# Four-layer graph network: unchanged rows read straight from x, slots found in a table of single values, and the dense steps spread over five stages from combine 0 on

## The diff under test

- Dense chunks are loaded straight from x by whichever stage works on them; `c0b` is added in SBUF, by GpSimd, one step ahead (a third add for each dense step). Gather 0 no longer reads, adds and stores all of x. It adds `c0b` to its gathered source rows and stores them by edge slot in T2.
- The slot of each node lies in a table of its own, SLOT, one value for each node, set to -1 in setup. 196 indirect scatters of 128 single values fill it (26 in masks, 54 in the softmax of layer 0, 116 in combine 0), and 196 indirect gathers read it for the source nodes in combine 0. From these, seven small operations of VectorE make the indices for gathers 1 to 3. Combine 0 no longer scatters whole rows, and T2 has no 129th column.
- The 199 ticks of the dense pipeline before its tail are spread: gather 0 none, combine 0 38, gather 1 44, combine 1 44, gather 2 48, relations 25. Before, the four stages from gather 1 on had 49 each.
- Gather stages have four buffers for the rows of each side where there were two.
- In combine 0, as in gather 2, ScalarE scales the dense rows and VectorE multiplies by `g2b`.

```diff
+SLOTS_IN_MASKS, SLOTS_BEFORE_C = 26, 80
 LAG = 6
+NX = 5
...
-    T2 = dram("T2", (EP + NDC * CH, F + 1))
+    T2 = dram("T2", (2 * EP, F))
     T3 = dram("T3", (EP + NDC * CH, F))
+    SLOT = dram("SLOT", (N, 1))
...
-    X = [sb(f"X{i}", [P, G, F + 1], F32) for i in range(4)]
+    X = [sb(f"X{i}", [P, G, F], F32) for i in range(NX)]
...
+    FLAG, IDX3 = GDST[:, :].bitcast(F32), SRC
...
+            sp.wait_ge(none, 1)
+            sp.dma_start(SLOT.rearrange("(p n) a -> p (n a)", n=800), HT[0:125, 0:800]).then_inc(st0, 16)
...
+            pool.memset(HT[0:125, 0:800], -1.0).then_inc(none, 1)
...
+    SPREAD = {"a0": 0, "c0": 38, "a1": 44, "c1": 44, "a2": 48, "r": 25}
+    FIRST, END = -1, NDC + LAG + 2
+    BEGIN, _t = {}, FIRST
+    for _ph in ("a0", "c0", "a1", "c1", "a2", "r"):
+        BEGIN[_ph] = _t
+        _t += SPREAD[_ph]
+
+    def ticks(ph, c):
+
+        if ph not in SPREAD:
+            return []
+        if c == NCH:
+            return list(range(BEGIN["r"] + SPREAD["r"], END))
+        n = SPREAD[ph]
+        return list(range(BEGIN[ph] + c * n // NCH, BEGIN[ph] + (c + 1) * n // NCH))
+
+    def stage_of(t):
+
+        return [ph for ph in BEGIN if BEGIN[ph] <= t][-1]
+
+    BY_ACT = {t: stage_of(t) not in ("a0", "a1") for t in range(FIRST, END)}
+    SHARED = {t: stage_of(t) in ("c1", "r") for t in range(FIRST, END)}
+    ADDS = {t: "dve" if stage_of(t) == "a0" else "pool" for t in range(FIRST, END)}
+
+    def at(t, lag):
+
+        d = t - lag
+        return 0 <= d < NDC, d, d % 4, d // 4
+
+    def count(mode, lag, t):
+
+        return sum(1 for u in range(FIRST, t + 1) if mode[u] and at(u, lag)[0])
...
+        for lag in ((-1, -2) if t == FIRST else (-2,)):
+            ok, d, s, q = at(t, lag)
             if ok:
-                sync_wait(sp, d_x3, d - 3)
-                sp.dma_start(X[s][:, :, :].rearrange("p g f -> p (g f)"),
-                             T2[bass.ds(d * CH + EP, CH), :].rearrange("(p g) f -> p (g f)", g=G)).then_inc(d_ld[s], 16)
+                at_least(sp, d_x3, d - NX + 1)
+                rows = min(CH, N - d * CH)
+                sp.dma_start(X[d % NX][0:rows // G, :, :].rearrange("p g f -> p (g f)"),
+                             x[d * CH:d * CH + rows, :].rearrange("(p g) f -> p (g f)", g=G)).then_inc(d_ld[d % NX], 16)
...
+        if ADDS[t] == "dve":
+            dense_adds(dve, t)
+
+    def dense_adds(eng, t):
+
+        okn, dn, sn, qn = at(t, -1)
+        ok1, d1, s1, q1 = at(t, 1)
+        ok5, d5, s5, q5 = at(t, 5)
+        if okn:
+            xn = X[dn % NX][:, :, :]
+            eng.wait_ge(d_ld[dn % NX], (dn // NX) * 16 + 16)
+            eng.tensor_tensor(xn, xn, wide(c0b[:, :]), ALU.add).then_inc(d_x1, 1)
         if ok1:
 
+            eng.wait_ge(d_u, d1 + 1)
+            x1 = X[d1 % NX][:, :, :]
+            eng.tensor_tensor(x1, x1, wide(be2b[:, :]), ALU.add).then_inc(d_xb, 1)
         if ok5:
 
+            eng.wait_ge(d_x3st[s5], q5 * 16 + 16)
+            eng.wait_ge(d_u3, d5 + 1)
             x3 = X3[s5][:, :, :]
+            eng.tensor_tensor(x3, x3, U3[s5 % 2][:, :, :], ALU.add).then_inc(d_xh, 1)
...
-        SR = [take(G * SW).rearrange("p (g f) -> p g f", f=SW) for _ in range(2)]
-        DR = [take(G * SW).rearrange("p (g f) -> p g f", f=SW) for _ in range(2)]
+        NB = 4
+        SR = [take(CH).rearrange("p (g f) -> p g f", f=F) for _ in range(NB)]
+        DR = [take(CH).rearrange("p (g f) -> p g f", f=F) for _ in range(NB)]
...
-                        if first:
-                            for i in range(3):
-                                sp.dma_start(X[i][:, :, 0:F], x[i * CH:(i + 1) * CH, :].rearrange("(p g) f -> p g f", g=G)).then_inc(x_ld[i], 16)
...
-                        for i in range(4):
-
-                            sync_wait(sp, x_add, c * 4 + (i + 1))
-                            sp.dma_start(T2[bass.ds((c * 4 + i) * CH + EP, CH), :].rearrange("(p g) f -> p (g f)", g=G),
-                                         X[i][:, :, :].rearrange("p g f -> p (g f)")).then_inc(x_st[i], 16)
-                        sync_wait(sp, d_ldr[b], (q + 1) * 64)
-                        sp.dma_start(D0[bass.ds(c * CH, CH), :].rearrange("(g p) f -> p g f", p=P), DR[b][:, :, :]).then_inc(st_d0[b], 16)
...
+                def store_first(c):
+
+                    sp.wait_ge(d_ldr[c % NB], times(c, 4))
+                    sp.dma_start(D0[c * CH:(c + 1) * CH, :].rearrange("(g p) f -> p g f", p=P), DR[c % NB]).then_inc(st_d0[c % NB], 16)
+                    sp.wait_ge(s_x1, c + 1)
+                    sp.dma_start(T2[EP + c * CH:EP + (c + 1) * CH, :].rearrange("(g p) f -> p g f", p=P), SR[c % NB]).then_inc(st_s0[c % NB], 16)
...
-                        dve.scalar_tensor_tensor(IT[:, 0:4], SR[b][:, :, F], 0.0, SRCF[:, bass.ds(c * G, G)],
-                                                 ALU.is_lt, ALU.mult).then_inc(fl, 1)
...
-                        last = dve.tensor_tensor(IDX2[:, bass.ds(c * G, G)], IT[:, 0:4], SR[b][:, :, F], ALU.add)
...
+                        dve.tensor_tensor(SR[b], SR[b], wide(c0b[:, :]), ALU.add).then_inc(s_x1, 1)
...
+    slots_stored, slots_found = lasting("slots_stored"), lasting("slots_found")
+
+    def slot_scatter(pool, i):
+
+        pool.indirect_dma_start(out=SLOT, out_offset=bass.IndirectOffsetOnAxis(ap=ENDO[:, i:i + 1], axis=0),
+                                in_=SLOTF[:, i:i + 1], in_offset=None, bounds_check=N - 1,
+                                oob_is_err=False).then_inc(slots_stored, 16)
+
+    def slot_gather(pool, i):
+
+        pool.indirect_dma_start(out=FLAG[:, i:i + 1], out_offset=None, in_=SLOT,
+                                in_offset=bass.IndirectOffsetOnAxis(ap=SRC[:, i:i + 1], axis=0)).then_inc(slots_found, 16)
...
+                for i in range(0, SLOTS_IN_MASKS):
+                    slot_scatter(pool, i)
...
+                    for i in range(SLOTS_IN_MASKS, SLOTS_BEFORE_C):
+                        slot_scatter(pool, i)
...
-                    dve.tensor_copy(NEW[b][:, :, F], SLOTF[:, bass.ds(c * G, G)]).then_inc(fl, 1)
-                    dve.tensor_tensor(NEW[b][:, :, 0:F], BK[2 + b][:, :].rearrange("p (g f) -> p g f", g=G),
-                                      OLD[b][:, :, 0:F], ALU.add).then_inc(nw, 1)
+                    dve.tensor_tensor(NEW[b], BK[2 + b][:, :].rearrange("p (g f) -> p g f", g=G),
+                                      OLD[b], ALU.add).then_inc(nw, 1)
...
+                    dve.tensor_copy(NMR[:, :], SRC[:, :]).then_inc(ix, 1)
+                    dve.tensor_scalar(MEAN[:, :], SLOTF[:, :], EP + 1.0, None, ALU.add).then_inc(ix, 1)
+                    dve.wait_ge(ix, 2)
+                    dve.tensor_scalar(NMR[:, :], NMR[:, :], EP + 1.0, None, ALU.add).then_inc(ix, 1)
+                    dve.wait_ge(slots_found, 16 * NT)
+                    dve.wait_ge(ix, 3)
+                    dve.scalar_tensor_tensor(MEAN[:, :], FLAG, 0.0, MEAN[:, :], ALU.is_lt, ALU.mult).then_inc(ix, 1)
+                    dve.scalar_tensor_tensor(NMR[:, :], FLAG, 0.0, NMR[:, :], ALU.is_lt, ALU.mult).then_inc(ix, 1)
+                    dve.wait_ge(ix, 5)
+                    dve.tensor_tensor(IDX2[:, :], MEAN[:, :], FLAG, ALU.add).then_inc(ix, 1)
+                    dve.tensor_tensor(IDX3[:, :], NMR[:, :], FLAG, ALU.add).then_inc(ix, 1)
+                    dve.wait_ge(ix, 7)
...
-                                out=T2[:, :], out_offset=bass.IndirectOffsetOnAxis(ap=ENDN[:, c * G + g:c * G + g + 1], axis=0),
-                                in_=NEW[b][:, g, :], in_offset=None, bounds_check=EP + N - 1, oob_is_err=False).then_inc(sc[b], 16)
...
+                jobs = NT - SLOTS_BEFORE_C + NT
+
+                def body(k, j):
+                    c = k * 4 + j
+                    for t in ticks(ph, c):
+                        dense_pool(pool, t)
+                    if l == 0:
+                        for n in range(c * jobs // NCH, (c + 1) * jobs // NCH):
+                            i = n + SLOTS_BEFORE_C - NT
+                            if i < 0:
+                                slot_scatter(pool, NT + i)
+                            else:
+                                if i == 0:
+                                    pool.wait_ge(slots_stored, 16 * NT)
+                                slot_gather(pool, i)
...
-    phase_a(1, 0)
+    phase_a(1)
```

More of the change, by code:

```diff
@@ L433, in dense_sp, with wide @@
-    def dense_sp(sp, ph, j, k):
-        ok, d, s, q = at(ph, j, LAG + 1, k)
+    def wide(row):
+        return row.unsqueeze(1).broadcast_to([P, G, F])
+    def dense_sp(sp, t):
+        ok, d, s, q = at(t, LAG + 1)
         if ok:
-            sync_wait(sp, d_out, d + 1)
-            if isinstance(d, int) and d == NDC - 1:
+            sp.wait_ge(d_out, d + 1)
+            if d == NDC - 1:
                 rows = N - d * CH
@@ L466, in program @@
[L466 to L486, removed]
+            sp.wait_ge(d_x3, d + 1)
@@ L488, in rstd2, with dense_dve, dense_dve_first @@
```

(140 more changed lines are left out.)

508 lines of the change are left out of this document (202 added, 306 removed).

## What the kernel has to compute

```python
h = jnp.maximum(_layernorm(x), 0.0)
x = x + elu(gat(h, edge_index, W, att_src, att_dst) + bias)       # layer 0
h = jnp.maximum(_layernorm(x), 0.0)
x = x + edge_attention(h, edge_index, edge_attr_64)               # layer 1
h = jnp.maximum(_layernorm(x), 0.0)
x = x + layernorm(relation_sum(h) + h) * gamma + beta             # layer 2
h = jnp.maximum(_layernorm(x), 0.0)
x = x + relu(ln_gamma * layernorm(gat_mean(h)) + ln_beta)         # layer 3
```

## Baseline

| | before |
|---|---|
| median of 3 runs | 4085.0 us (4075.63 to 4087.62) |
| profiled execution: its time, and its span | 4076.11 us, 4074.3 us |
| VectorE busy | 3092.8 us, 76% |
| TensorE busy | 2843.5 us, 70% |
| GpSimd busy | 2532.5 us, 62% |
| ScalarE busy | 2272.0 us, 56% |
| DMA | 741.12 MB, 182 GB/s over the span |

### Its profile

How to read it: one execution, slowest core, us unless ns; L and a number is a source line. 1 busy time by engine, 2 the same in 40 slices (tenths; PEclk the granted TensorE clock), 3 DMA queues, 4 the chain that set the end, 5 groups by cost and what they waited for, 6 DMA issues and landing times. The chain is left out here.

```text
span 4074.3 us, 48161 instructions
## 1 busy us (share of the span) xinstructions
PE 2843.5 (70%) x8712; PEld 1346.9 (33%) x8712; DVE 3092.8 (76%) x11838; ACT 2272.0 (56%) x6945; POOL 2532.5 (62%) x2318
## 2 busy tenths in 40 slices
PE   1656561553798983666677776888888599469997
PEld 1222220211343431333344443444444333134443
DVE  3444435665699996999999998999999633479997
ACT  0222220211687871999888885777777655223333
POOL 1777760666555650666677774777777577247786
PEclk7888885555899996889777777999999799789998
DMA  2999982876444542777644453555555255379997
GB/s 77 270 270 278 276 258 97 193 186 162 130 136 131 146 133 76 211 214 214 200 143 145 148 149 107 164 162 159 156 163 164 89 161 160 104 242 324 330 322 228
DMA packets 742417, 741.12 MB, mean 182 GB/s; under 512 B 98065, under 2 KB 530610, under 8 KB 742116
## 3 DMA queue, kind: packets, MB, share of 16 engines
q1 hardware_dynamic: 698212, 650.88, 53.3%
q0 software_dynamic: 43904, 87.17, 8.9%
HBM read 486.78 MB, written 254.11 MB: 182 GB/s over the span
## 5 line engine op out<-in xcount | busy, mean ns | idle before, releaser
L712 PE MATMUL Q<-WW,U3T 128*128 128x256 f32 x1568 | 490.9, 467 | 0.0
L778 POOL DMA_INDIRECT ARENA<-T,IDX x392 | 391.2, 998 | 125.7 <-issue 106.0
L609 POOL TENSOR_TENSOR X<-X,be2b 128x512 f32<-128x512 f32 x196 | 235.2, 1200 | 297.9 <-ACT UU L679 211.1
L712 PEld LDWEIGHTS Q<-WW,U3T 128*128 128x128 f32 x1568 | 341.7, 229 | 152.4 <-issue 100.6
L892 DVE TENSOR_TENSOR X<-X,c0b 128x512 f32<-128x512 f32 x196 | 136.1, 695 | 304.3 <-DMA X<-in_x_dram 302.7
L646 ACT ACTIVATE U<-X,SMnm,SMr 128x128 f32<-128x128 f32 x784 | 321.1, 482 | 63.2 <-DVE SMnm L534 63.2
L1544 POOL DMA_INDIRECT T<-ARENA,ENDN x196 | 197.9, 1010 | 217.8 <-DVE ARENA L1486 163.6
L987 PE MATMUL BK<-ARENA,CC 128*128 128x512 f32 x392 | 243.2, 705 | 78.4 <-ACT ARENA L927 78.4
L906 DVE BATCH_NORM_STATS2 STS<-ARENA 128x6 f32<-128x128 f32 x784 | 169.3, 278 | 167.5 <-DMA ARENA<-T,IDX 167.5
L1717 PE MATMUL BK<-ARENA,W2T 128*128 128x512 f32 x392 | 223.9, 678 | 102.0 <-DVE ARENA L1835 102.0
L778 POOL DMA_INDIRECT ARENA<-in_x_dram,SRC x196 | 203.8, 1040 | 145.0 <-POOLq L98 77.4
(11 more groups left out here) (268 smaller groups left out, 7979.3 us busy)
## 6 DMA issues: line engine op xcount, KB each, us to landing
ARENA<-AL SPq DMA_DIRECT2D x296, 256.0 KB
T<-X SPq DMA_DIRECT2D x196, 258.0 KB, 3.7
ARENA<-T SPq DMA_DIRECT2D x196, 258.0 KB, 3.3
X<-T SPq DMA_DIRECT2D x196, 258.0 KB, 3.9
T<-X SPq DMA_DIRECT2D x196, 256.0 KB, 3.4
X<-in_x_dram SPq DMA_DIRECT2D x195, 256.0 KB, 5.9
out_dram<-O SPq DMA_DIRECT2D x195, 256.0 KB, 3.1
T<-ARENA SPq DMA_DIRECT2D x98, 258.0 KB
```

The source lines that it names most:

```text
L609: pool.tensor_tensor(x, x, be2b[:, :].unsqueeze(1).broadcast_to([P, G, F]), ALU.add).then_inc(d_xb, 1)
L712: last = te.matmul(Q[:, g, :], U3T[s5 % 2][:, g * P:(g + 1) * P], WW3[:, :], start=False, stop=g % 2 == 1)
L778: pool.indirect_dma_start(out=SR[b][:, g, :], out_offset=None, in_=source, in_offset=bass.IndirectOffsetOnAxis(ap=index[:, c * G + g:c * G ...
```

## On the chip

The edit cost 5.7% of the run time.

The change made the kernel slower: 4312.42 us (median, 4309.53 to 4391.86), where the kernel before took 4080.32 us beside it. The ratio is 1.0568, 95% interval 1.0536 to 1.0600. I had forecast 4155 us, with a range up to 4215.

The account below looks back on a forecast made before the run. GpSimd was taken to pace gather 0 and combine 0, VectorE gather 1, combine 1 and relations. Terms -15 + 20 + 241 - 42 - 30 + 5 - 105 = +74 us on 4085 gave about 4159; predicted 4155, between 4030 and 4215.

Parts of the forecast that it names:

- the third add: GpSimd's extra add in each dense step, priced at 1.27 us in gather 2 and counted among combine 0's three adds.
- near the limit in gather 2: Gather 2 keeps 48 dense steps; GpSimd's added 1.27 us brings it near a chunk's 9.1 us there: +5 us.
- gather 1 to lose five dense steps: Gather 1, paced by VectorE, loses 5 of 49 dense steps at about 7.4 us and the flag work: -42 us.
- combine 1 to lose five: Combine 1, paced by VectorE, loses 5 dense steps at about 5 us and its slot column: -30 us.
- The price of a single-value transfer: 392 single-value transfers replace 196 row scatters; each, still 128 indices, is priced at 1.25 us like the gathers.
- The rival: A single-value transfer costs under 1.0 us, VectorE paces combine 0 at about 440 us, total about 4035; chance of faster 0.31.
- Combine 0 was forecast at about 562 us (+241): In combine 0 GpSimd paces: 312 transfers, 390 us, plus 38 dense steps with three adds, 148 us; 545 with ends; +241.
- VectorE's own 415 us: In combine 0 VectorE needs 180 + 38 x 6.2 = 415 us, below GpSimd's 538 us.
- The overrun before combine 0: Eighty transfers go into the 112 us between gather 0 and combine 0 and overrun their two blocks: +20 us.
- gather 0 stays paced by GpSimd's issue: Gather 0: GpSimd still issues 392 gathers, about 490 of 521 us; only its waits and longer issues go: -15 us.
- relations -94 for -105: The relations stage loses 24 dense steps, taken at 4.4 us each because VectorE's chain through TensorE then shows: -105 us.

## Afterwards

### Why the prediction was wrong

The stages named here run one after the other: gather stages fetch the rows of the edges of a layer, combine stages sum them by target, relations is layer 2; dense steps, for all 100,000 nodes, are interleaved with them. Below, u is layer 2's sum for the dense rows before its layernorm, x3 are the dense rows that come out of layer 2, and the small operation is VectorE's on 128x4 elements that makes the negative mean of x3.

The forecast was the right way, slower, and a third of the size: +74 us for +232.

**Main cause of the outcome: the add of `elu(bias)` that GpSimd now does in each dense step, and during which VectorE's operations with two inputs in SBUF stand still.** With that one add left out, everything else kept, the kernel took 4119.59 us, ratio 1.0137 (1.0104 to 1.0170) instead of 1.0568: within 2% of the kernel before. So the add is worth about 4.3 of the 5.7 per cent (1.0568 / 1.0137 = 1.0425, some 175 us; the profiled spans differ by 189). Before, VectorE did it in gather 0, where it was busy 210 of 521 us and GpSimd paced the stage; taking it away there, with the load and the store of all of x, gave back 25 us in all. By stages the add cost 114 us in gather 1, 33 in combine 1, 32 in combine 0, 11 in relations and 2 in gather 2.

**The step that failed: the third add was priced on GpSimd only.** The prediction counted 1.27 us of GpSimd for each step, in combine 0 and near the limit in gather 2, and nothing where VectorE paces. It took gather 1 to lose five dense steps at 7.4 us (-42 us, measured +33) and combine 1 to lose five at 5 us (-30, measured +2). GpSimd had room in both stages (busy 349 of 548 and 289 of 400 us), but its adds hold up VectorE. In gather 1 the small operation took 1084 ns for 142, and that for x3 870 ns for 650. Of the 44 small operations the 31 that overlapped an add each ended within 0.04 us of its end, and the 13 that met none took 0.14 us. The statistics, with one input, kept 273 ns. With the add left out gather 1 took 448 us, 81 less than before, combine 1 30 less, gather 2 3 less and relations 105 less; the forecast for these four was -42, -30, +5 and -105. So the terms fit where the add is gone, and gather 1 gains more because GpSimd's other two adds no longer meet the operation for x3 (347 ns; at 650 ns the kernel before already paid for such meetings). The reverse trial agrees: when VectorE, busy 542 of 548 us, took over all three adds in gather 1 (3 x 0.68 us for each step), the stage became 61 us shorter.

The Trainium skill says so, on the page "SBUF — State Buffer", section "Who interferes with whom": a VectorE instruction with two SBUF inputs contends with a GpSimd instruction that reads SBUF, and one with at most one SBUF input outside the two-port modes doesn't. The trace agrees on both: 1084 for 142 ns, and 273 for 275 ns for the statistics. It also names `tensor_scalar` among those that can enter a two-port mode; the `tensor_scalar` of combine 0 took 925 ns for 486 here, and 493 ns in the kernel that has no dense step, and so no add of GpSimd, in that stage.

**The price of a single-value transfer was about right.** It was taken as 1.25 us, like the gather of a whole row, and measured 1.28 for a gather and 1.39 for a scatter on average. The rival, that a value costs less than 1.0 us, is refuted: with 4 bytes behind an address or 512, GpSimd's time for 128 addresses was the same.

**Combine 0 was forecast at about 562 us (+241) and took 602.** The reason given, GpSimd alone, was half of the truth. The forecast put the next limit, VectorE's own 415 us, far below; in fact without any transfer the stage still took 561 us, with VectorE busy 448 of 540 us. There the dense step and the edge chunk form a loop: ScalarE waits for the mean of u from VectorE, and VectorE waits for the ELU that ScalarE does behind all the dense work. A turn took 13.9 us, 2.6 of it two table loads, since exponential and square root alternate. With no exponential and no transfers the stage took 492 us, with only one of the two left out 561 and 565. The prediction added up busy times and never followed a value from engine to engine. The third add, which the forecast counted here with 48 us of GpSimd, made 32: without it the stage took 570 us.

On those loads, the Trainium skill, page "ScalarE: Activation LUTs", section "What ACT_TABLE_LOAD costs", has 1283 ns for a load, which the trace shows to the nanosecond, and another 1380 ns of drain. The trace of combine 0 shows no such time: each of its 72 loads began within 0.03 us after the operation before it, and the next operation within 0.13 us after the load. Taking 71 loads out gave back 69 us of stage, 1.0 us each; by then VectorE paced the stage.

**The overrun before combine 0 was undersized**: +20 us forecast, +51 measured. Eighty transfers at 1.28 us need 102 us. They lay in two blocks only, masks and softmax, which lasted about 28 and 45 us, and each block ends with its slowest engine. After the softmax had stored its weights, 39 us passed until the first load of combine 0. Without the transfers the stretch was 89 us again. In all, the transfers are worth 1.3 per cent of the time (1.0568 against 1.0433). No kernel left out both the third add and the transfers. If their costs simply add up, which is an estimate, it would be as fast as the kernel before (1.0137 x 1.0433 / 1.0568 = 1.001).

**Right:** gather 0 stays paced by GpSimd's issue, -25 us for -15 with some 60% of its DMA traffic gone (392 transfers at 1.28 us are 502 us, not the 490 written); relations -94 for -105. Moving dense steps to combine 0 was not the loss: with none of them there, combine 0 took 417 us, and the later stages lost more than it gained, for 4411.98 us in the whole (ratio 1.0860). The last stage, whose code is unchanged in substance, came out 12 us shorter; why, was not tried.

### What to carry to other kernels

Before work is moved to an engine with room, look at what its neighbour runs at that moment: a GpSimd `tensor_tensor` beside VectorE operations with two SBUF inputs can cost VectorE up to its full length (0.94 of 1.27 us on average for one small operation), and VectorE may be the engine that paces. It can pay to give such adds to the saturated VectorE (gather 1 became 61 us shorter) or to have them fall beside its statistics. Whether the whole change wins with all its adds placed so was not tried; with gather 1's alone on VectorE it was still slower than the kernel before (ratio 1.0504). For a gather or scatter issued by GpSimd, count the instructions of 128 addresses, not the bytes. And when two pipelines are interleaved in one stage, follow the values around, since a loop between two engines that are 72% and 83% busy can set the pace.

### What the runs showed of the hardware that I had not expected

- GpSimd's adds (1.27 us) stop a VectorE operation as small as 128x4: about 1.6 us in most of the cases where it met one, 0.14 us where it met none. Operations with one input from PSUM and one from SBUF did not stretch (691 ns for 693 in combine 0).
- Leaving one add out of three took 2.6 us from each dense step of gather 1 (114 us / 44), twice the add's own length, since the other two then fell beside operations that don't wait: the operations for x3 became shorter by 4 x 0.52 us and the small operation by 0.76 us. The cost of this contention hangs on the phase: in gather 2 with the same code, x3 took 750, 851, 919 or 1077 ns in different runs.
- A scatter or gather of 128 single floats took GpSimd 1069 or 993 ns, one gather of 128 rows of 512 bytes 944 to 1016 ns in the same kernel.
